# Two edge layers of a graph network: one-hots made one supertile ahead, a new split between one-hots and table rows, and more buffers

### What does this kernel compute?

```python
def _L1_gnn_ref(features, edge_src, edge_dst, edge_type, edge_emb, w_ih, w_hh, b_ih, b_hh):
    A = edge_emb[edge_type].reshape(-1, MSG_DIM, HID_DIM)
    h_src = features[edge_src]
    msg = jnp.einsum('emh,eh->em', A, h_src)
    m = jax.ops.segment_sum(msg, edge_dst, num_segments=n_nodes)
    ...  # a GRU step on m and features

def _L3_gnn_ref(h, he, Ws, Wa, weight, w_comp, src, dst, rel_type):
    ...
    msg = jnp.einsum('ei,eio->eo', h_src, W_rel[rel_type]) * e
    h_out = jax.ops.segment_sum(msg, dst, num_segments=n_nodes)
```

### What does the change do?

The second layer's supertiles are no longer paired: the first 3 go by one-hots, and of the other 199 90 go by the table and 109 by one-hots (112 in all), spread evenly. VectorE makes the one-hots of supertile i+1 before the typed rows of i-1, and TensorE gathers supertile i behind that. Fetched rows have 8 buffers in place of 2. All indices and types are loaded at once. The type table is made ahead of the node table, in 13 pieces that are stored as they are ready, without the barrier; the scratch for it lies in a buffer of the third layer's matrix, which is loaded again at the end (2,744 KB). In the fourth layer 104 supertiles go by the table in place of 106, table rows have 12 buffers in place of 6, the target one-hots 3 and 4 in place of 2 and 2, and 12 of the table's tiles are made in the first turn and 4 in each later one.

```diff
-PLAIN, LEAD, DIRECT = 11, 2, 106
+LEAD1, DIRECT1, ROWS_AHEAD = 3, 90, 12
+PLAIN, LEAD, DIRECT = 11, 2, 104
...
@@ -1280,106 +1287,128 @@
         def typed_layer(h_tok):
 
             s = ExitStack()
-            parts, fold, part_toks = gather_tables(s, h_tok)
-            prep = ExitStack()
-            table = sb(prep, "T1", [P, NT, R8 * F])
-            d = dict(Y=dinvB, ps=banks(prep, "T1_ps", 8), free={})
...
-            for b in range(0, NT, 4):
...
-                    pe.wait_ge(*free[i])
-                for n in range(b, b + m):
-                    ins = pe.matmul(d["ps"][i][:, (n - b) * P:(n - b + 1) * P], d["Y"][0:F, n * P:(n + 1) * P], w("emb_in"), start=True, stop=True)
...
-            s_table = Counted(nc, "table_stored")
-            stored = s_table.by(sp.dma_start(t1_dram.rearrange("(t p k) o -> p t (k o)", p=P, k=R8), table[:, :, :]), 16)
-            need(sp, stored)
-            nc.all_engine_barrier()
-            prep.close()
-
-            PAIRS = SG // 2
+            kinds = ["table" if k >= LEAD1 and (k - LEAD1 + 1) * DIRECT1 // (SG - LEAD1) > (k - LEAD1) * DIRECT1 // (SG - LEAD1) else "matmul" for k in range(SG)]
+            PK = [k for k in range(SG) if kinds[k] == "matmul"]
+            GK = [k for k in range(SG) if kinds[k] == "table"]
+            n = len(PK)
+            after = [[g for g, k in enumerate(GK) if PK[i] < k and (i + 1 == n or k < PK[i + 1])] for i in range(n)]
+            RG = 8
...
+            hot = [sb(s, "hot0", [P, GJ, SE], F16)[:, :, :],
+                   dinvB[:, 0:half].bitcast(F16).rearrange("p (j e) -> p j e", j=GJ)]
+            typed = [dinvB[:, half + b * SE:half + (b + 1) * SE].bitcast(F16).rearrange("p (z e r f) -> p z e r f", z=2, e=SUP, r=R8)
...
+            spare = ring[0][:, :, :].rearrange("p k d -> p (k d)").bitcast(I32)
+            t8A, idxA = spare[:, 0:ET], spare[:, ET:2 * ET].bitcast(U32)
+            stage = [spare[:, 2 * ET + b * SE // 2:2 * ET + (b + 1) * SE // 2].bitcast(F32).rearrange("p (t c) -> p t c", c=P) for b in range(4)]
...
-            dsth = [sb(s, f"dsth{b}", [P, SUP, WIN], F16) for b in range(3)]
-            dstw = [sb(s, f"dstw{b}", [P, SUP, WIN]) for b in range(2)]
-            rows = [sb(s, f"rows{b}", [P, SUP, F]) for b in range(2)]
+            dsth = [sb(s, f"dsth{b}", [P, SUP, WIN], F16) for b in range(2)]
+            dstw = [sb(s, f"dstw{b}", [P, SUP, WIN]) for b in range(3)]
+            rows = [sb(s, f"rows{b}", [P, SUP, F]) for b in range(RG)]
...
+            types_ready = s_all.by(sp.dma_start(t8A, t["t8_pm"]), 16)
+            index_ready = s_index.by(sp.dma_start(idxA, i1_dram.bitcast(U32)), 16)
...
+                    m = min(4, NT - b)
+                    if i >= 4:
+                        pe.wait_ge(*kept[i - 4])
+                    for j in range(m):
+                        ins = pe.matmul(four[i % 4][:, j * P:(j + 1) * P], Y[0:F, (b + j) * P:(b + j + 1) * P], w("emb_in"), start=True, stop=True)
+                    tok = c_t.by(ins)
+                    to, fro = stage[i % 4][:, 0:m, :], four[i % 4][:, 0:m * P].rearrange("p (t c) -> p t c", c=P)
+                    if i % 2:
...
+                    s_tab[i % 4].by(sp.dma_start(t1_dram[b * P * R8:(b + m) * P * R8, :].rearrange("(t p k) o -> p t (k o)", p=P, k=R8), to), 16)
+                return kept, tok
...
+            def fetch_rows(g):
+                b, k = g % RG, GK[g]
+                if g == 0:
+                    pool.wait_ge(*index_ready)
+                    for x in s_tab:
+                        pool.wait_ge(x.sem, x.n)
+                if g >= RG:
+                    pool.wait_ge(*a_tok[g - RG])
+                for j in range(SUP):
+                    r_tok_[g] = r_in[b].by(pool.indirect_dma_start(
+                        rows[b][:, j, :], None, t1_dram, bass.IndirectOffsetOnAxis(ap=idxA[:, k * SUP + j:k * SUP + j + 1], axis=0)), 16)
+
...
-            for i in range(PAIRS + 3):
-                if i < PAIRS:
-                    load_keys(i)
-                    fetch_rows(i)
-                    make_hot(i)
-                    make_dst(i)
-                    gather(i, 0)
-                    select(i, 0)
...
+            load_keys(0)
+            load_keys(1)
+            turned = turn_rows()
+            kept, table_made = make_table(turned)
+            parts, fold, part_toks = gather_tables(s, h_tok)
+            need(dve, iota_ready)
+            make_hot(0)
+            dve.wait_ge(*table_made)
+            pe.wait_ge(*kept[-1])
+            pe.wait_ge(*kept[-2])
+            need(pe, *part_toks)
+            for i in range(n + 3):
+                if 1 <= i < n - 1:
+                    load_keys(i + 1)
+                if i < n:
+                    for g in after[i]:
+                        fetch_rows(g)
+                if 1 <= i <= n:
                     fold_rows(i - 1)
                     keep_rows(i - 1)
+                if i >= 2 and i - 2 < n:
+                    for g in after[i - 2]:
+                        make_dst(g)
+                if i + 1 < n:
+                    make_hot(i + 1)
+                if 1 <= i <= n:
                     make_typed(i - 1)
-                if i < PAIRS:
+                if i < n:
+                    gather(i, 0)
                     gather(i, 1)
-                    select(i, 1)
-                if 1 <= i <= PAIRS:
-                    row_sums(i - 1)
-                    put_sums(i - 1, 1, a_tok[i - 1], ps_a)
-                if 2 <= i <= PAIRS + 1:
+                if 2 <= i <= n + 1:
                     sum_types(i - 2)
                     keep_types(i - 2)
-                if 3 <= i <= PAIRS + 2:
+                if i >= 3:
                     messages(i - 3)
-                    put_sums(i - 3, 0, m_tok[i - 3], ps_m)
+                    put_sums(PK[i - 3], m_tok[i - 3], ps_m, i - 3)
+                    for g in after[i - 3]:
+                        row_sums(g)
+                        put_sums(GK[g], a_tok[g], ps_a, g)
...
+            chunk_back = Counted(nc, "chunk_back").by(sp.dma_start(ring[0][:, :, :].rearrange("p k d -> p (k d)"), adj[passes.held[0]]), 16)
+            return Counted(nc, "dinv_back").by(act.dma_start(dinvB[:, :], dinv_dram.to_broadcast([P, NP])), 16), chunk_back
...
-            dstP, dstG = ([flat[b].bitcast(F32)[:, HOT // 2 + z * SUP * WIN:HOT // 2 + (z + 1) * SUP * WIN].rearrange("p (e w) -> p e w", e=SUP)
-                           for b in range(2)] for z in range(2))
+            dstP, dstG = ([flat[z].bitcast(F32)[:, HOT // 2 + b * SUP * WIN:HOT // 2 + (b + 1) * SUP * WIN].rearrange("p (e w) -> p e w", e=SUP)
+                           for b in range(3)] for z in range(2))
+            dstG.append(flat[2].bitcast(F32)[:, 0:SUP * WIN].rearrange("p (e w) -> p e w", e=SUP))
...
-            RG, MC = 6, 2 * F + 1
+            RG, RT, MC = 6, 12, 2 * F + 1
...
+            W34 = SUP * (MC + 1)
+            table_rows = [flat[3].bitcast(F32)[:, b * W34:(b + 1) * W34].rearrange("p (e c) -> p e c", e=SUP) for b in range(RT - RG)]
+            table_rows += [x[:, :, :] for x in rows]
...
             def fetch_table_rows(g):
+                b, k = g % RT, GK[g]
                 if g == 0:
                     pool.wait_ge(*index_ready)
                     for m in range(NT - 3, NT):
                         pool.wait_ge(s_tab[m % 3].sem, 16 * (m // 3 + 1))
-                fetch_rows(PLAIN + g, RC, t3_dram, idxA[:, GK[g] * SUP:(GK[g] + 1) * SUP])
+                if g >= RT:
+                    pool.wait_ge(*a_tok[GK[g - RT]])
+                elif g >= RT - RG:
+                    pool.wait_ge(*slot_free[max(r for r in range(PLAIN) if r % RG == g - (RT - RG))])
+                for j in range(SUP):
+                    rt_tok[g] = r_in[b].by(pool.indirect_dma_start(
+                        table_rows[b][:, j, 0:RC], None, t3_dram, bass.IndirectOffsetOnAxis(ap=idxA[:, k * SUP + j:k * SUP + j + 1], axis=0)), 16)
 
...
+            TILES = [0] + [12 + 4 * i for i in range(PLAIN - 1)] + [NT]
...
-                tiles = range(i * NT // PLAIN, (i + 1) * NT // PLAIN) if i < PLAIN else ()
+                tiles = range(min(NT, TILES[i]), min(NT, TILES[i + 1])) if i < PLAIN else ()
...
-                        dstg_tok[g] = make_dst(dstG[g % 2], GK[g], a_tok.get(GK[g - 2]) if g >= 2 else None)
+                        dstg_tok[g] = make_dst(dstG[g % 4], GK[g], a_tok[GK[g - 4]] if g >= 4 else None)
                         rows_tok[g] = weigh_rows(g)
...
-        dinv_tok = typed_layer(h_tok)
+        dinv_tok, chunk_back = typed_layer(h_tok)
         x_tok = gru_step(tag)
         dve.wait_ge(*dinv_tok)
+        pe.wait_ge(*chunk_back)
```

More of the change, by code:

```diff
@@ L1017, in layers_fast @@
         passes = Passes()
+        keys_in = [Counted(nc, f"keys_in{b}") for b in range(2)]
+        rows_in = [Counted(nc, f"rows_in{b}") for b in range(ROWS_AHEAD)]
+        sums_out = [Counted(nc, f"sums_out{h}") for h in range(2)]
```

(163 more changed lines are left out.)

65 lines of the change are left out of this document (18 added, 47 removed).

### What does the profiler show before the change?

How to read it: one execution, slowest core, us unless ns; L and a number is a source line. 1 busy time by engine, 2 the same in 40 slices (tenths; PEclk the granted TensorE clock), 3 DMA queues, 4 the chain that set the end, 5 groups by cost and what they waited for, 6 DMA issues and landing times. The chain is left out here.

```text
span 4584.3 us, 75424 instructions
## 1 busy us (share of the span) xinstructions
PE 3783.0 (83%) x26729; PEld 2026.1 (44%) x26729; DVE 2757.3 (60%) x6758; ACT 1166.7 (25%) x2566; POOL 2186.2 (48%) x2029
## 2 busy tenths in 40 slices
PE   3777777689999985888888888855899989999895
PEld 2344444345445443333333333343456555555553
DVE  7999999522221112555555555533488777777675
ACT  1555555200110000222222222210532222222211
POOL 0000000373000001877777777730767777777775
PEclk7999999889989986899999999967699988889887
DMA  4111112574614553121222211127842222222222
GB/s 145 53 54 53 53 53 63 213 293 157 236 55 194 204 213 121 33 35 32 35 32 35 35 32 35 32 44 255 302 130 49 43 41 46 43 43 44 39 43 33
DMA packets 373762, 419.28 MB, mean 91 GB/s; under 512 B 277149, under 2 KB 313127, under 8 KB 362247
## 3 DMA queue, kind: packets, MB, share of 16 engines
q1 hardware_dynamic: 258942, 368.07, 24.0%
q0 software_dynamic: 60288, 28.90, 5.9%
q10 hardware_dynamic: 54154, 17.42, 1.8%
HBM read 321.56 MB, written 92.58 MB: 90 GB/s over the span
## 5 line engine op out<-in xcount | busy, mean ns | idle before, releaser
L1363 POOL DMA_INDIRECT rows<-typed_table,gidx x808 | 955.9, 1183 | 255.8 <-issue 240.4
L1657 POOL DMA_INDIRECT l_rows<-typed_table,l_idxA x848 | 940.2, 1109 | 285.3 <-issue 253.6
L1111 PE MATMUL L_ps<-ring,L_T 128*128 128x448 fp8e4 (+1 forms) x4802 | 690.7, 396 | 74.6 <-DMA ring<-adj 52.0
L481 PE MATMUL cells<-keys,lows 128*128 128x392 f16 x2352 | 536.5, 349 | 193.3 <-DVE keys L463 193.1
L1694 PE MATMUL l_ps_g<-ring,h_part 128*128 128x512 f16 (+1 forms) x2380 | 615.1, 394 | 0.0
L463 DVE TENSOR_SCALAR keys<-iotaC,recs 128x392 f16<-128x392 f16 x2352 | 572.4, 322 | 1.3
L1111 PEld LDWEIGHTS L_ps<-ring,L_T 128*128 128x128 f16 (+1 forms) x4802 | 337.8, 107 | 415.9 <-issue 71.8
L531 ACT ACTIVATE ring<-cells 128x392 fp8e4<-128x392 f32 x784 | 389.9, 497 | 377.2 <-PE cells L481 375.7
L481 PEld LDWEIGHTS cells<-keys,lows 128*128 128x128 f16 x2352 | 279.4, 149 | 446.1 <-DVE keys L463 418.6
L1392 PE MATMUL ps_g<-hot,h_part 128*128 128x512 f16 (+1 forms) x1428 | 421.8, 434 | 36.2 <-DVE hot L1375 36.2
L1118 DVE SCALAR_TENSOR_TENSOR L_Y<-L_ps,L_scale,dinvB 128x448 f32<-128x448 f32 x98 | 66.9, 684 | 609.3 <-PE L_ps L1111 609.3
(11 more groups left out here) (248 smaller groups left out, 4413.0 us busy)
## 6 DMA issues: line engine op xcount, KB each, us to landing
ring<-adj SPq DMA_DIRECT2D x70, 2744.0 KB, 10.5
adj<-ring SPq DMA_DIRECT2D x14, 2744.0 KB, 8.9
typed_table<-ring SPq DMA_DIRECT2D x49, 765.0 KB, 5.5
krow<-src_div_row SPq DMA_DIRECT2D x101, 256.0 KB
l_krow<-src_div_row SPq DMA_DIRECT2D x85, 256.0 KB
l_trow<-type_row SPq DMA_DIRECT2D x96, 180.0 KB
l_rows<-typed_table,l_idxA POOLq DMA_INDIRECT x848
rows<-typed_table,gidx POOLq DMA_INDIRECT x808
```

The lines of the kernel that those rows point to most:

```text
L481: ins = pe.matmul(cells[g % CB][:, 0:COLS], lows[g // QG % 3][:, :, g % QG * KT + j], keys[g % OB][:, j, :], start=j == 0, stop=j == KT - 1)
L1111: ins = pe.matmul(bank[at:at + rows, 0:CH], d["T"][:, k, 0:rows], ring[r][:, k, :], start=n < side, stop=n >= NT - side, tile_position=(0, ...
L1363: r_tok_[i] = r_in[b].by(pool.indirect_dma_start(rows[b][:, j, :], None, t1_dram, bass.IndirectOffsetOnAxis(ap=gidx[b][:, j:j + 1], axis=0 ...
L1657: r_tok_[r] = r_in[b].by(pool.indirect_dma_start(rows[b][:, j, 0:width], None, table, bass.IndirectOffsetOnAxis(ap=index[:, j:j + 1], axis ...
```

### What were the times without the change?

| what | value |
|---|---|
| median of 3 runs | 4588.79 us (4584.4 to 4589.78) |
| the profiled execution's own time | 4589.62 us, span 4584.3 us |
| TensorE busy, whole span | 3783.0 us (83%) |
| GpSimd busy, whole span | 2186.2 us (48%) |
| second layer, from its last input to its first gather (1758.5 to 1819.8) | 61 us |
| second layer, loop (1820 to 3034): TensorE / VectorE / GpSimd busy, granted clock | 1010 / 664 / 953 of 1214 us, 0.92 |
| GRU step with loads and the next norm (3034 to 3103) | 69 us |
| fourth layer, while its table is made (3213 to 3340): TensorE / GpSimd busy, clock, DMA share | 108 / 87 of 127 us, 0.72, 0.87 |
| fourth layer, 3340 to 3520: TensorE / VectorE / GpSimd busy, clock | 177 / 160 / 131 of 180 us, 0.97 |
| fourth layer, 3520 to 4500: TensorE / VectorE / GpSimd busy, clock | 899 / 735 / 769 of 980 us, 0.89 |
| one pair of the second layer (from 2203.8 on), TensorE at the full clock | fold 0.56, gathers 2 x 3.5, row sums 1.07, type sums 0.64, message 0.29 us |

### What was predicted before the run?

The prediction took GpSimd's fetches to bound both edge layers. It summed 4589 - 84 (second layer's loop) - 17 (earlier start) + 4 (reload) - 35 (fourth layer) to about 4457 us, and predicted 4455 us, range 4410 to 4500 us.

### What happened to the run time?

Faster: a run takes 3.6% less time than it did.

The kernel after takes 4426.8 us (median of 8 runs, 4424.2 to 4429.3) against 4590.7 us for the kernel before in the same session (8 runs); the ratio is 0.9641, 95% interval 0.9631 to 0.9652. That is 164 us less. The profiled execution spans 4423.2 us against 4584.3.

What follows compares the result with a forecast made beforehand.

Steps and rivals of the forecast that it cites:

- GpSimd's indirect fetches set the pace of the second layer, before and after: Second layer's loop: 808 GpSimd fetches fill its 1214 us, 12.0 us a pair; after, about 1125 us of GpSimd work.
- The loop's sum: Second layer's loop: 90 x 9.9 + 112 x 2.1 = about 1125 us on GpSimd, taken as 1130 us, 84 us less.
- the second term: Second layer's loop: VectorE's one-hot and typing work lengthens GpSimd's fetches by 2.1 us for each of 112 one-hot supertiles.
- The first price: Second layer's loop: a table supertile's fetches take at the shortest 8 x 1.24 = 9.9 us on GpSimd.
- The one-hots made a supertile ahead: Second layer's loop: TensorE's wait for one-hots goes away, as they are ready a supertile earlier; no separate size given.
- The earlier start of the second layer: Second layer's start: first gather about 44 us after the layer's input instead of 61 us, 17 us less.
- The reload of the borrowed buffer: GRU step: reloading the borrowed buffer delays the step's loads by about 4 us.
- The fourth layer: Fourth layer: fewer table supertiles, more buffers and earlier tiles, with TensorE getting close to the bound; 35 us less taken.
- Two supertiles fewer: Fourth layer: two table supertiles fewer take 2 x 11.4 us off GpSimd's line.
- The 12 buffers: Fourth layer: GpSimd runs on where it waited for slots, some 30 us in all beside issue.
- Making the first 12 tiles at once: Fourth layer: making the table's tiles earlier gives at most 8 us, as their DMA share is already 0.87.
- The way to the other side, a lower clock of TensorE: Second layer: clock near 0.75 makes its loop 1400 us, the end about 4700 us; slower by over 0.2% given 0.04.

### Why was the prediction right, and where a term was off?

The measured 4426.8 us lie inside the predicted range (4410 to 4500 us), 28 us below the predicted 4455 us. Point by point:

- **GpSimd's indirect fetches set the pace of the second layer, before and after: right, and the main cause of the gain.** The loop went from 1214 to 1080 us with 90 supertiles by the table in place of 101. With the old split alone put back the kernel took 4517.3 us, 90.5 us more, though TensorE had less to do. So the split made 90 of the 164 us, 8.2 us for each of 11 supertiles. GpSimd never idled in the loop after but for the 0.30 us between two fetches, and TensorE waited 58 us for rows. The other 39 us of the loop's gain are there at the old split too: 27 us are the same 808 fetches being busy for less (928.9 us in place of 955.9 us), 6 us shorter pauses between them, 6 us a shorter way from the last fetch to the last sums.
- **The loop's sum, 9.9 us of fetches at the shortest for each of 90 table supertiles and 2.1 us of lengthened fetches for each of 112 one-hot supertiles, taken as 1130 us: the second term was mis-sized, the sum was off by 50 us.** The first price held: 8 shortest fetches of 0.94 us with 0.30 us behind each are 9.9 to 10 us. The second was read from the old loop as all that was left over, and carried over. Taken from the fetches themselves it was 1.9 us before (194 us of lengthening for 101 one-hot supertiles, the rest of the 2.1 us being the first price rounded down, 6 us of longer pauses and the loop's ends) and only 1.6 us after (177 us for 112). 90 x 10 + 112 x 1.6 gives 1079 us, and the loop took 1080. The marginal price of the two together, 9.9 - 2.1 = 7.8 us, had been close to the 8.2 us measured.
- **Why it was 1.6 and not 2.1.** A fetch is held when it starts while a VectorE operation is running, mostly for about the rest of that operation. Sorted by what ran at their start, the 454 fetches before and 248 after that found VectorE idle, or with less than 0.1 us of its operation left, took 0.00 us longer than the shortest on average. The typing products (two operations of 1.2 us) caught 105 fetches for 0.87 us each before and 114 for 0.44 us each after. The same operations fall differently against the fetches in the new order. This is read from timelines; that it is the moment and not the amount of VectorE's work is borne out by two runs. One made 90 comparisons of 0.68 us twice: 4422.1 us, no change. The one with the old split put back had as much VectorE work beside its fetches as the kernel before (749 and 747 us), and 27 us less of lengthening. What locks the two into the better phase was not tried.
- **The one-hots made a supertile ahead: I counted their removed wait as part of the gain on TensorE's side, and it is worth nothing that the times show.** With each supertile's one-hots made in its own iteration the kernel took 4428.1 us against 4426.8. They are finished in time either way, since VectorE is busy for two thirds of the loop only.
- **Eight buffers instead of two:** with four buffers, the fewest that this order of the program can have, the kernel took 4438.1 us, 11 us more (18 us by the ratios to the kernel before), from one wait of 23.1 us at the start of the loop. They aren't the cause of the steady pace: with two, GpSimd's 37 waits for a free buffer were no longer than the usual 0.30 us between fetches.
- **The earlier start of the second layer, 17 us predicted: 21 us measured** (61.3 to 40.4 us from input to first gather), with no barrier, no wait for the whole store and the keys loaded beforehand. In both traces the first gather waits last for the first one-hots, 20.4 us before and 8.9 us after. What each of the three gave was not tested.
- **The reload of the borrowed buffer, 4 us predicted: 8 us in the GRU step** (68.7 to 76.3 us), and 3 us in the layer behind. Issuing the step's two loads took 19.4 us after and 13.4 us before. That the reload in front of them on the same queue is the cause was not tested.
- **The fourth layer, 35 us predicted: 17 us measured.** Two supertiles fewer give 14 us rather than 23, from the first table fetch to the last: here too the one-hot supertiles that replace them put time back on the fetches. The 12 buffers were to let GpSimd run on through some 30 us that it waited for slots; that wait did not exist. 27 us of it was one wait for the table, which buffers can't shorten, and the other 4.6 us are 15 waits of 0.3 us, the usual distance between two fetches. With the old split of this layer put back 7 us of gain stay, and they are shorter fetches (932.9 us for 848 in place of 940.2 us); which edit made them so is open. Making the first 12 tiles at once did not bring the table forward: the first table fetch comes 154.2 us after the layer's input and came 151.8 us after it before.
- **The way to the other side, a lower clock of TensorE: didn't come.** The granted clock of the loop is 0.95 after and 0.92 before; with fewer waits TensorE was busy for 1001 of 1080 us.

The errors lie on both sides, 50 us too little in the loop and 18 us too much in the fourth layer, and partly cancel, so that the total came closer than its two large terms.

### What carries over to other kernels?

Where two engines share the work of one loop by a split, price a moved unit on the bounding engine by both of its effects: what it takes off (here 10 us of fetches) and what its replacement puts back through contention (here 1.6 to 1.9 us). An undo of the split alone tells the bound at once: the time rose by 90 us while the busier engine got less work. Preparing data earlier on an engine with a third of its time free bought nothing that the times show (1.3 us); before crediting such a move, see whether the engine behind it waits for that data at the pace that the bound allows.

### What did the runs show of the hardware?

GpSimd's indirect fetches are held by VectorE's operations, and VectorE's not by the fetches. In the kernel after a fetch that found VectorE idle at its start took 0.95 us on average, the shortest of all taking 0.94 us, whatever VectorE began later. One that started behind the beginning of the comparison with 0.62 us left took 0.49 us longer on average (78 fetches). The typing products took 1.222 us where they began inside a fetch (204 of them) and 1.225 us elsewhere (20). In the kernel before:

```profile
2199.80 0.69 DVE L1428 TENSOR_TENSOR dsth<-iota,dloc 128x512 f16<-128x512 f32 x1 [6.01 <-ACT G L1421]
2200.05 1.26 POOL L1363 DMA_INDIRECT rows<-typed_table,gidx  x1 [0.30 <-issue]
2200.41 2.35 DVE L1432 TENSOR_TENSOR dinvB<-G,tyh 128x1024 f16<-128x1024 f16 x2
2201.61 2.02 POOL L1363 DMA_INDIRECT rows<-typed_table,gidx  x1 [0.30 <-issue]
```

The fetch at 2200.05 started with 0.44 us of a comparison to go and took 0.32 us longer; that at 2201.61 started at the change from the first to the second product of about 1.18 us and took 1.08 us longer. So long VectorE operations are the costly ones, and of two such products in a row a fetch waits for the first alone. Not every pair is like that. In the kernel after:

```profile
2193.66 0.47 DVE L1411 TENSOR_SCALAR hot<-klast,W 24x1024 f16<-24x1024 f16 x1
2193.77 1.92 POOL L1401 DMA_INDIRECT rows<-typed_table,ring  x1 [0.30 <-issue]
2194.06 0.67 DVE L1451 TENSOR_TENSOR dsth<-iota,dloc 128x512 f16<-128x512 f32 x1
```

The fetch started with 0.36 us of the last one-hot comparison to go, a comparison of the target keys began right behind that, and the fetch took 0.98 us longer, about the rest of both. All 27 such fetches of the kernel after were held for 0.97 us on average, 26 of its 177 us of lengthening. In the kernel before 48 fetches had the second operation right behind the first and took 0.84 us longer, and 42 had it 0.4 us later and took 0.24 us longer. Why this pair holds a fetch throughout and two products do not was not tested.

By the Trainium skill, page "SBUF — State Buffer", section "SBUF: two separate sides", VectorE and GpSimd share a port pair that is an exclusive lock: a VectorE operation with two inputs in SBUF, against a GpSimd one that reads SBUF, keeps it for its whole instruction if it starts first, and the other way round. The traces agree for a fetch that starts behind a VectorE operation, with 0.49 us for 0.62 us left; the other direction they don't show, by the 1.222 and 1.225 us above. The same page of the Trainium skill, section "Who interferes with whom", reports that a tensor_tensor was not seen to stall a DMA of GpSimd's, but also says that an operation with two inputs in SBUF contends with a GpSimd instruction that reads SBUF. Here tensor_tensor operations do lengthen its indirect fetches, whose indices lie in SBUF, by up to 1.08 us: for these fetches the second statement holds and the first does not.
